# Feed-forward stage of a two-layer transformer kernel: three passes in the rounded fp32 type in place of each fp32 matmul

### Which function is being tuned?

```python
# layer 0: x is [16, 128, 128]
ada = (c @ W_ada + b_ada)[:, None, :]
shift1, scale1, gate1, shift2, scale2, gate2 = jnp.split(ada, 6, axis=-1)
h = _layernorm(x) * (1.0 + scale1) + shift1
...                                       # attention, 16 heads of 8
x = x + gate1 * attn_out
h = _layernorm(x) * (1.0 + scale2) + shift2
ff = jax.nn.gelu(h @ W1 + b1, approximate=False) @ W2 + b2    # 128 -> 512 -> 128
x = x + gate2 * ff
# layer 1
h = _ln(x, ln1_g, ln1_b) + shift
qkv = (h @ Wqkv.T).reshape(b, n, 3, H, HD)
q = _ln(qkv[:, :, 0].transpose(0, 2, 1, 3), qn_g, qn_b)      # k likewise
...                                       # attention, 16 heads of 64; gate; top-k experts
```

### What does the change do?

W1 and W2 are each split into an upper part in the rounded type (a ScalarE copy, before the last attention step) and a lower part (a GpSimd subtraction). The activations are split as well: ScalarE copies hB into hH and DVE subtracts to get hL; ScalarE evaluates each gelu twice, once to fp32 and once to the rounded type, and GpSimd subtracts the two to get gL. Each fp32 matmul becomes three passes: upper by upper, lower weights by upper activations, upper weights by lower activations. front_ff moves from behind the fourth chunk to behind the second, shift_ff moves ahead of gate_ff on DVE, and the pieces of layer 1's weights on ScalarE are placed one step later. Buffers are placed in memory that later stages reuse, and a few semaphores of the routing stage are merged.

```diff
             def hidden_ff(n, c):
-                pe.wait_ge(S["b_hT"], n + 1)
+                pe.wait_ge(S["b_hh"], n + 1)
                 if FC0 * n + c >= 2:
-                    pe.wait_ge(S["b_g"], FC0 * n + c - 1)
-                nc.tensor.matmul(bank((2, 5)[c % 2]), W1[:, 128 * c:128 * c + 128], hB[:, n % 2, :], start=True,
-                                 stop=True).then_inc(S["b_f1"], 1)
+                    pe.wait_ge(S["b_gh"], FC0 * n + c - 1)
+                o, w = bank((2, 5)[c % 2]), slice(128 * c, 128 * c + 128)
+                nc.tensor.matmul(o, W1H[:, w], hH[:, n % 2, :], start=True, stop=False)
+                nc.tensor.matmul(o, W1L[:, w], hH[:, n % 2, :], start=False, stop=False)
+                pe.wait_ge(S["b_hl"], n + 1)
+                nc.tensor.matmul(o, W1H[:, w], hL[:, n % 2, :], start=False, stop=True).then_inc(S["b_f1"], 1)
 
             def out_ff(n, c):
-                pe.wait_ge(S["b_g"], FC0 * n + c + 1)
+                pe.wait_ge(S["b_gh"], FC0 * n + c + 1)
                 if n and c == 0:
                     pe.wait_ge(S["b_f"], n)
-                nc.tensor.matmul(bank(0), W2[:, c, :], gB[:, c, :], start=(c == 0), stop=(c == FC0 - 1))\
+                nc.tensor.matmul(bank(0), W2H[:, c, :], gH[:, c, :], start=(c == 0), stop=False)
+                nc.tensor.matmul(bank(0), W2L[:, c, :], gH[:, c, :], start=False, stop=False)
+                pe.wait_ge(S["b_gl"], FC0 * n + c + 1)
+                nc.tensor.matmul(bank(0), W2H[:, c, :], gL[:, c, :], start=False, stop=(c == FC0 - 1))\
                     .then_inc(S["b_f2"], 1)
...
                     out_ff(n - 1, c)
                     hidden_ff(n, c)
-                front_ff(n + 1)
+                    if c == 1:
+                        front_ff(n + 1)
                 tail_ff(n - 1)
...
             step0(B - 2, True, True, False, True)
+            act.wait_ge(ld_w2, 64)
+            nc.scalar.activation(W1H[:, :], W1[:, :], ACT.Copy).then_inc(S["b_w"], 1)
+            nc.scalar.activation(W2H[:, :, :], W2[:, :, :], ACT.Copy).then_inc(S["b_w"], 1)
             step0(B - 1, True, False, False, True)
 
+            def upper_h(n):
+                act.wait_ge(S["b_hT"], n + 1)
+                nc.scalar.activation(hH[:, n % 2, :], hB[:, n % 2, :], ACT.Copy).then_inc(S["b_hh"], 1)
+
             def gelu(n, c):
+
                 act.wait_ge(S["b_f1"], FC0 * n + c + 1)
                 if n:
                     act.wait_ge(S["b_f2"], FC0 * (n - 1) + c + 1)
-                nc.scalar.activation(gB[:, c, :], bank((2, 5)[c % 2]), ACT.Gelu, bias=p("b1", c)).then_inc(S["b_g"], 1)
+                x1 = bank((2, 5)[c % 2])
+                nc.scalar.activation(gB[:, c, :], x1, ACT.Gelu, bias=p("b1", c)).then_inc(S["b_g"], 1)
+                nc.scalar.activation(gH[:, c, :], x1, ACT.Gelu, bias=p("b1", c)).then_inc(S["b_gh"], 1)
...
+            def lower_h(n):
+                dve.wait_ge(S["b_hh"], n + 1)
+                V.tensor_tensor(hL[:, n % 2, :], hB[:, n % 2, :], hH[:, n % 2, :].bitcast(f32), ALU.subtract)\
+                    .then_inc(S["b_hl"], 1)
...
+            pool.wait_ge(S["b_w"], 2)
+            Q.tensor_tensor(W1L[:, :], W1[:, :], W1H[:, :].bitcast(f32), ALU.subtract).then_inc(S["b_w"], 1)
+            Q.tensor_tensor(W2L[:, :, :], W2[:, :, :], W2H[:, :, :].bitcast(f32), ALU.subtract)\
+                .then_inc(S["b_w"], 1)
+
+            def lower_g(n, c):
+                pool.wait_ge(S["b_g"], FC0 * n + c + 1)
+                pool.wait_ge(S["b_gh"], FC0 * n + c + 1)
+                Q.tensor_tensor(gL[:, c, :], gB[:, c, :], gH[:, c, :].bitcast(f32), ALU.subtract)\
+                    .then_inc(S["b_gl"], 1)
...
             norm_x1(0)
             norm_x1(1)
+            for c in range(FC0):
+                lower_g(2, c)
             for m in range(2):
                 for j in range(4):
+                    if m == 0:
+                        lower_g(3, j)
                     norms(m, j)
```

More of the change, by code:

```diff
@@ L156, in cond_seq_kernel, with sb_ff @@
         rec1 = sb("rec1", [128, H1])
+        wmean = sb("wmean", [128, 2 * H1])
+        with ExitStack() as ff:
+            def sb_ff(name, shape):
+                return ff.enter_context(nc.sbuf_tensor(name, shape, f32r))
+            W1H, W1L = sb_ff("W1H", [128, F0]), sb_ff("W1L", [128, F0])
+            W2H, W2L = sb_ff("W2H", [128, FC0, D]), sb_ff("W2L", [128, FC0, D])
+            hH, hL = sb_ff("hH", [128, 2, 512]), sb_ff("hL", [128, 2, 512])
+            gH, gL = sb_ff("gH", [128, FC0, 512]), sb_ff("gL", [128, FC0, 512])
         o1 = sb("o1", [128, H1, HD1])
@@ L166, in cond_seq_kernel @@
         rs3 = sb("rs3", [128, 1])
-        wmean = sb("wmean", [128, 2 * H1])
         gm = sb("gm", [128, B])
@@ L236, in cond_seq_kernel @@
         a_ot a_rec a_o a_oo a_o2 a_wo a_aT a_xo a_x1
-        b_st b_mv b_ve b_rs b_xn b_xT b_hT b_f1 b_g b_f2 b_f b_fT b_x2
+        b_w b_st b_mv b_ve b_rs b_xn b_xT b_hT b_hh b_hl b_f1 b_g b_gh b_gl b_f2 b_f b_fT b_x2
         c_st c_mv c_ve c_rs c_xn c_xT c_hr c_hf c_hT c_qk c_qr c_sq c_hv c_ss c_sse c_rq c_qn c_T c_qkT c_vp c_v c_s c_m c_dg
         c_sT c_e c_pv c_rec c_o c_oT c_oTs c_wo c_x3 c_xs c_st3 c_mv3 c_ve3 c_rs3 c_xg c_x3T c_x3Ts c_g c_gs
-        d_gm d_gsub d_ge d_gs d_gr d_gp d_gpr d_T d_GT d_same d_cand d_cnt d_sum d_nsat d_digit d_found d_base d_low d_masks d_sums d_scan d_lim d_eqt
-        d_C d_off d_offs d_hi d_inA d_inC d_CE d_row d_rr d_le d_nle d_xout d_rows
+        d_gm d_gsub d_ge d_gp d_gpr d_T d_GT d_same d_cand d_cnt d_sum d_nsat d_digit d_found d_base d_low d_masks d_sums d_scan d_lim
+        d_C d_off d_offs d_inC d_CE d_row d_rr d_le d_nle d_xout d_rows
         e_gx e_T e_gT e_f1 e_g e_f2 e_yb e_y e_out""".split()
@@ L478, in _ @@
             pe.wait_ge(ld_w2, 64)
+            pe.wait_ge(S["b_w"], 4)
             turn_a0(B - 2)
@@ L959, in upper_weights @@
                     .then_inc(pre_wr, 1)
+            upper_h(0)
             gelu(0, 0)
@@ L967, in _ @@
             gelu(0, 2)
+            upper_h(1)
+            gelu(0, 3)
             upper_weights(2)
-            gelu(0, 3)
-            upper_weights(3)
             for c in range(FC0):
@@ L973, in _ @@
                 if c < 2:
-                    upper_weights(4 + c)
+                    upper_weights(3 + c)
+                if c == 2:
+                    upper_h(2)
+            upper_weights(5)
             for c in range(FC0):
                 gelu(2, c)
+                if c == 2:
+                    upper_h(3)
             for c in range(FC0):
@@ L1269, in _ @@
             step0(B - 1, False, False, False, False, True, True)
+            lower_h(0)
             norm_ff(1)
@@ L1276, in _ @@
             stats_ff(3)
+            lower_h(1)
             lower_weights(0)
@@ L1280, in _ @@
             lower_weights(2)
+            shift_ff(2)
             gate_ff(0)
-            shift_ff(2)
+            lower_h(2)
             add_ff(0)
@@ L1289, in _ @@
             lower_weights(5)
+            shift_ff(3)
             gate_ff(1)
-            shift_ff(3)
+            lower_h(3)
             hidden1(0)
@@ L1413, in _ @@
             dve.wait_ge(S["d_ge"], 1)
[L1414 to L1417, removed]
+            V.tensor_reduce(gs[:, :], GP[:, :, :], AX.X, ALU.add).then_inc(S["d_gm"], 1)
+            dve.wait_ge(S["d_gm"], 2)
+            V.reciprocal(gr[:, :], gs[:, :]).then_inc(S["d_gm"], 1)
+            dve.wait_ge(S["d_gm"], 3)
             V.tensor_tensor(GP[:, :, :], GP[:, :, :], gr[:, :].unsqueeze(2).to_broadcast([128, B, E]), ALU.mult)\
@@ L1530, in _ @@
             V.scalar_tensor_tensor(eqt[:, :], eqs[:, :], lim[:, 1:2], eqm[:, :], ALU.is_le, ALU.mult)\
-                .then_inc(S["d_eqt"], 1)
-            dve.wait_ge(S["d_eqt"], 1)
+                .then_inc(S["d_lim"], 1)
+            dve.wait_ge(S["d_lim"], 3)
             V.tensor_tensor_scan(CC[:, 0:128], eqt[:, :], gtm[:, :], 0.0, ALU.add, ALU.add).then_inc(S["d_C"], 1)
@@ L1545, in _ @@
             dve.wait_ge(S["d_offs"], 1)
-            V.tensor_tensor(hiS[:, :], CC[:, 128:129], CC[:, 127:128], ALU.add).then_inc(S["d_hi"], 1)
+            V.tensor_tensor(hiS[:, :], CC[:, 128:129], CC[:, 127:128], ALU.add).then_inc(S["d_offs"], 1)
             by_expert(128, 130).then_inc(S["d_CE"], 1)
-            dve.wait_ge(S["d_hi"], 1)
-            V.tensor_scalar(inA[:, :], k("slots"), hiS[:, :], None, ALU.is_lt).then_inc(S["d_inA"], 1)
-            dve.wait_ge(S["d_inA"], 1)
+            dve.wait_ge(S["d_offs"], 2)
+            V.tensor_scalar(inA[:, :], k("slots"), hiS[:, :], None, ALU.is_lt).then_inc(S["d_offs"], 1)
+            dve.wait_ge(S["d_offs"], 3)
             V.scalar_tensor_tensor(inC[:, :], k("slots"), CC[:, 128:129], inA[:, :], ALU.is_ge, ALU.mult)\
@@ L1670, in _ @@
             for j in range(4):
+                if j == 2:
+                    rsqrt_ff(2)
+                    lower_g(0, 0)
+                if j == 3:
```

(6 more changed lines are left out.)

### Where does the old version spend its time?

How to read it: one execution, slowest core, us unless ns; L and a number is a source line. 1 busy time by engine, 2 the same in 40 slices (tenths; PEclk the granted TensorE clock), 3 DMA queues, 4 the chain that set the end, 5 groups by cost and what they waited for, 6 DMA issues and landing times.

```text
span 613.1 us, 12797 instructions
## 1 busy us (share of the span) xinstructions
PE 519.3 (85%) x3993; PEld 388.6 (63%) x3993; DVE 397.6 (65%) x1000; ACT 285.5 (47%) x540; POOL 305.3 (50%) x368
## 2 busy tenths in 40 slices
PE   3888888887999999999999999999999994428920
PEld 2455555544446788878887888888887883317920
DVE  3577777775767768776777677867886526682310
ACT  1444444554456665566556655665557421003400
POOL 1433333324158665676558655766577200027754
PEclk9999999996999999999999999999999995558975
DMA  8400000000120000000000000000000004002221
GB/s 305 183 1 0 0 0 0 0 2 1 34 105 2 1 1 2 1 0 0 0 0 0 0 0 0 0 0 0 0 0 0 1 2 143 0 14 48 40 26 17
DMA packets 10920, 14.18 MB, mean 23 GB/s; under 512 B 912, under 2 KB 9488, under 8 KB 10512
## 3 DMA queue, kind: packets, MB, share of 16 engines
q1 hardware_dynamic: 8080, 11.71, 5.5%
q0 software_dynamic: 2816, 2.16, 2.6%
HBM read 10.66 MB, written 3.21 MB: 23 GB/s over the span
## 4 chain that ended last, share of the span: by engine, by line
PE 63%; issue 13%; DVE 11%; POOL 7%; DMA 3%; ACT 2%; DVEq 1%; SPq 0%; POOLq 0%; ACTq 0%
PE PS L307 9%; PE PS L521 9%; PE PS L536 7%; PE PS L546 4%; PE PS L618 3%; PE PS L341 3%; PE PS L550 3%; PE PS L547 3%; DVE mneg L1052 3%; PE PS L330 3%; PE PS L761 3%; PE PS L524 3%; PE PS L773 2%; PE PS L594 2%; PE PS L724 2%
## 5 line engine op out<-in xcount | busy, mean ns | idle before, releaser
L1616 POOL TENSOR_TENSOR rq<-sse,mhalf 128x8 f32<-128x8 f32 x64 | 105.2, 1644 | 7.9 <-POOL sse L1612 5.7
L521 PE MATMUL PS<-QT,KT 64*128 64x128 f32 x512 | 73.9, 285 | 0.0
L521 PEld LDWEIGHTS PS<-QT,KT 64*128 64x128 f32 x512 | 61.7, 187 | 14.6 <-issue 14.4
L1690 POOL TENSOR_TENSOR diag<-identb,mneg 128x512 bf16<-128x512 bf16 x64 | 66.1, 1055 | 3.9 <-DVE mneg L1243 3.9
L879 ACT ACTIVATE qr<-PS 128x512 f32<-128x512 f32 x64 | 38.5, 602 | 60.1 <-DVE qn L1234 43.7
L536 PE MATMUL PS<-Va,EX 128*128 128x65 f32 x512 | 62.5, 270 | 0.0
L536 PEld LDWEIGHTS PS<-Va,EX 128*128 128x128 f32 x512 | 61.2, 192 | 1.1
L1226 DVE TENSOR_REDUCE ss<-sq 128x8 f32<-128x512 f32 x64 | 43.6, 682 | 21.6 <-ACT sq L882 21.6
L910 ACT ACTIVATE EX<-PS 128x512 f32<-128x512 f32 x64 | 38.4, 600 | 40.0 <-PE PS L524 40.0
L1234 DVE TENSOR_TENSOR qn<-qr,rq 128x512 f32<-128x512 f32 x64 | 55.7, 891 | 1.0
L1627 POOL TENSOR_TENSOR Km<-kb,K 128x512 bf16<-128x512 bf16 x16 | 16.8, 1047 | 67.3 <-DVE kb L1046 67.3
(11 more groups left out here) (205 smaller groups left out, 1167.6 us busy)
## 6 DMA issues: line engine op xcount, KB each, us to landing
FC<-in_fc SPq DMA_DIRECT2D x2, 2048.0 KB, 11.8
FC<-in_wqkv SPq DMA_DIRECT2D x1, 1536.0 KB, 8.3
rows<-R SPq DMA_DIRECT2D x1, 1088.0 KB, 6.2
out<-X SPq DMA_DIRECT2D x1, 1024.0 KB, 5.1
X<-in_x SPq DMA_DIRECT2D x1, 896.0 KB, 7.2
W<-in_w SPq DMA_DIRECT2D x2, 256.0 KB, 8.2
Wout<-in_wout SPq DMA_DIRECT2D x1, 512.0 KB, 9.4
B2S<-in_b2s SPq DMA_DIRECT2D x1, 512.0 KB, 10.3
```

The source lines that it names most:

```text
L521: nc.tensor.matmul(PS[:, g % 2, 128 * i:128 * i + 128], KT[rows64(h), h // 2, :], QT[rows64(h), h // 2, :], start=(i == 0), stop=False, sk ...
L1616: Q.tensor_tensor(o, ve, mhalf[:, 0:w], ALU.pow).then_inc(s_out, 1)
L1690: Q.tensor_tensor(diag[:, GH * g:GH * g + GH, :], identb[:, :].unsqueeze(1).to_broadcast([128, GH, 128]), mneg[:, GH * g:GH * g + GH].unsq ...
```

### What were the times without the change?

| | |
|---|---|
| measured time, median of three | 616.02 us |
| profiled execution, its time | 614.87 us |
| profiled execution, its span | 613.1 us |
| TensorE matmul busy | 519.3 us (85%) |
| VectorE (DVE) busy | 397.6 us (65%) |
| ScalarE (ACT) busy | 285.5 us (47%) |
| GpSimd (POOL) busy | 305.3 us (50%) |
| mean granted TensorE clock | 0.934 |

### What did the forecast say?

TensorE was taken to set the feed-forward pace, with ScalarE becoming about equal after the change. Saving 5.4 us against costs of 8.2 us gave net 2.8 us more: 618.8 us, range 614.3 to 622.5 us.

### What happened to the run time?

New time over old: 1.020, so slower.

The changed kernel takes 627.25 us (median of six, 626.07 to 631.68 us) against 616.09 us before (six, 615.16 to 616.56 us): 11.2 us slower, a ratio of 1.020 with a 95% interval of 1.0163 to 1.0237. Its profiled execution took 627.85 us, with a span of 626.0 us against 613.1 us; the mean granted TensorE clock is 0.922 against 0.934.

The account below looks back on a forecast made before the run.

Parts of the forecast that it names:

- The term for GpSimd's queue: Feed-forward stretch: 16 subtractions on GpSimd, four of them between the 1.64 us norms the chain crosses next; about 1 us lost.
- the costs on ScalarE: Feed-forward stretch: each gelu runs twice; 1.0 us of work exceeding idle time plus pauses at group ends, 5.5 us together.
- the bubbles: ScalarE and TensorE handing work back and forth: estimated pauses of 1.5 us at the end of each of three groups.
- the weight copies: ScalarE's two copies of weights, ahead of the last attention step; up to 1 us lost.
- the 5.4 us saved on TensorE: Feed-forward matmuls: three passes take 0.69 us instead of 0.86 us, 0.17 us on each of 32, nearly all on the path.
- the squares group: Last feed-forward group, where squares(0, c) adds 1.20 us on ScalarE: 2.57 us a chunk against 2.41 us before; 0.7 us lost.

### Why was the prediction wrong?

The prediction said slower by 2.8 us, 618.8 us, with a range to 622.5 us. The direction was right and its reason was not; the measured 627.25 us lies outside. The term for GpSimd's queue was about 1 us and the subtractions there cost 11.8 us. Against that, neither the costs on ScalarE (5.5 us with the bubbles, 0.7 us and up to 1 us for the weight copies) nor the 5.4 us saved on TensorE showed in the time: without the subtractions the kernel took as long as the one before. These two nearly cancelled in the sum, so that the direction came out right is in large part luck.

**The main cause.** The 16 subtractions of gelu's lower part, 1.29 us each on GpSimd, hold the whole loss. With them left out, and every pass on TensorE and both gelus kept, the kernel took 615.46 us: 11.8 us less than the 627.25 us of the changed one, and the same as before the change (ratio 1.0006, interval 0.9981 to 1.0032). What they take is mostly GpSimd's queue. Its roots for layer 1's query and key norms (1.64 us for a tile of 8 heads) are what the entry into layer 1 waits for, and 8 of the subtractions stand among or just ahead of 8 of those root instructions.

**How the 11.8 us divide**, by medians. With 16 powers on 6 columns, about as long on GpSimd as the subtractions (1.32 against 1.29 us in the median) but hardly any data and read by nobody, the kernel took 624.29 us: 8.8 us for the queue. With subtractions of full size, still read by nobody, it took 625.90 us: 1.6 us more for holding up DVE, in the four normalizations of group 3 (2.99 us in place of 1.11 us) and those of group 2 (2.79 in place of 1.83 us); in the traces this puts the root of sequence 1 2.2 us later (176.32 against 174.09 us). With TensorE waiting for them, 627.25 us: 1.4 us more. The runs of neighbouring kernels overlap in the last two steps; the first step is far beyond their spread. By the start of the first tile that GpSimd writes for layer 1's attention (192.98, 200.93, 203.15 and 205.41 us) the three steps are 8.0, 2.2 and 2.3 us. The first step holds what the queue drags along, too: with the powers in front, a piece of GpSimd's centring fell beside the normalizations of group 2 (1.83 us in place of 1.11 us), and the granted clock was 0.66 from 190 to 200 us in place of 1.00. Of the 12.4 us between the first and the last of these starts 5.0 us arose before the root for sequence 1 (177.15 against 172.19 us), all of them already before the root for sequence 0 (168.57 against 163.61 us), and 7.5 us between the root for sequence 1 and the tile.

**The step on GpSimd was mis-sized.** The prediction saw that four subtractions stand between the norms and gave the queue about 1 us. It measured 8.8 us with the powers in the subtractions' places. The prediction counted only those four, at 1.06 us, and not the four for group 2, which are held behind one root that comes only at 177.15 us. From there GpSimd was busy 26.85 us of 29 us. Moving that single root behind group 2's subtractions brought the kernel to 624.03 us, 3.2 us back.

**The step on ScalarE failed.** The prediction took the second gelu for the new limit: 11.0 us more work against 13.8 us of idle time, with bubbles of 1.5 us at three groups, 5.5 us in all, and 0.7 us in the squares group. It held the new work against the idle time ahead of the gelus alone; ScalarE had 8.1 us more ahead of the tiles of layer 1. The work came as forecast (16 times 0.69 us), but leaving one gelu out, with the subtractions gone, gave 616.02 us against 615.46 us with both. It costs nothing measurable there, and in the changed kernel ScalarE still idled 14.7 us ahead of the gelus. Nor did the weight copies cost the 1.0 us given them: the first gelu started at 145.54 us against 145.71 us before.

**The saving was there and did not arrive.** A pass took 0.23 us at full clock, as forecast, and with the subtractions and one gelu gone TensorE was busy 16.10 us from 150 to 170 us against 19.51 us before. But that kernel is no faster than the one before. The prediction called nearly all of the 5.4 us the path. DVE was close behind, at 16.03 us busy of these 20 before and 17.79 us with the added subtractions for hL. The chain there goes through DVE's weight pieces, shift and gate, and hands fB to TensorE at 168.7 us against 168.2 us before. With both gelus and no gL subtractions TensorE's chain from one gate to the next then took 7.6 us in place of 8.9 us, but the fifth root for layer 1's norms started at 185.75 us against 185.69 us before. Leaving out the hL subtractions while both gelus stayed gave 616.45 us, no gain either. The change also put the shift ahead of the gate on DVE, 1.3 us for four instructions, and moved the transposes on TensorE; no run put these orders back, and none left out the hL subtractions and one gelu together. So what keeps the saving from arriving is read from the chain and stays open in part.

**A neighbour that was not foreseen.** GpSimd's subtractions hold up DVE instructions from SBUF to SBUF. When the hL subtraction was moved earlier as well, the four normalizations of group 3 (1.1 us alone) took 4.92 us beside four subtractions of 4.96 us together, TensorE idled 5.71 us, and the time rose from 624.03 to 627.71 us. The Trainium skill, in "SBUF — State Buffer", section "Who interferes with whom", says that DVE instructions in a two-port mode, or with two SBUF inputs against a GpSimd instruction that reads SBUF, contend for a port pair that one of them holds for its whole instruction. The trace agrees for the subtractions: about one small DVE instruction got through per subtraction of 1.24 us. Beside powers on 6 columns, which last as long and read SBUF too, the same four took 1.11 us, so there no such hold was measured.

**The clock added to it.** With TensorE's pauses of 2.7 and 3.8 us the granted clock fell to 0.50, the lower level of 1.2 GHz: passes took 0.43 us in place of 0.23 us from 157 to 163 us and from 179 to 184 us, and the mean over 150 to 170 us was 0.83 against 1.00 before. It fell once more behind waits for layer 1's tiles, to 0.50 from 195 to 197 us. No run held the clock up with the rest unchanged, so its own price is not separated.

### What carries over to other kernels?

Before work is moved onto an idle engine, look at what its queue carries next, not at its share of busy time: GpSimd was busy 1.89 us of 10 at 150 to 160 us, but its roots paced the entry into layer 1 some 25 us later. A root that waits long for its data holds up everything that was queued behind it, so put ready work ahead of late work, and look again at what it then runs beside: the first such move gave 3.2 us back, a second one lost 3.7 us. And when a second engine is nearly as busy as the one that is relieved (16.03 us against 19.51 us of 20), don't count on the relief: here none of it arrived.

### What did the runs show of the hardware?

- A subtraction on GpSimd with a 128x512 output in the rounded type took 1.28 us in the median (1.26 us at the least); one with fp32 output, of the same size but with a broadcast second operand, took 1.04 to 1.06 us. Which of the two differences costs the time was not parted.
- A power on GpSimd takes long on few columns: 0.56 us for 1, 1.01 us for 4, 1.32 us for 6 and 1.64 us for 8; some took 0.3 us more.
- DVE's normalizations of 128 columns (0.34 us each) took up to 1.38 us beside GpSimd subtractions on SBUF, and 0.34 us beside powers on 6 columns.
- A copy into the rounded type on ScalarE took 0.63 us; a gelu into it took 0.69 us, as long as one into fp32.
